# Key loops of a graph transformer layer: two chunks of queries to a PSUM bank, self scores in banks of their own, one-hots turned two groups ahead

**Profile.** How to read it: one execution, slowest core, us unless ns; L and a number is a source line. 1 busy time by engine, 2 the same in 40 slices (tenths; PEclk the granted TensorE clock), 3 DMA queues, 4 the chain that set the end, 5 groups by cost and what they waited for, 6 DMA issues and landing times.

```text
span 5715.9 us, 66344 instructions
## 1 busy us (share of the span) xinstructions
PE 4128.8 (72%) x18955; PEld 3117.4 (55%) x18955; DVE 3168.9 (55%) x6566; ACT 1180.9 (21%) x3658; POOL 3775.6 (66%) x3065
## 2 busy tenths in 40 slices
PE   4446663555976665488697666679999999987775
PEld 3323332333653333355456444468888888766765
DVE  6567777888156665788813688740001000158887
ACT  1112221001222222111121111133300000045553
POOL 4267778888845777888884677787888400037774
PEclk9765656998996666699896788889999999969998
DMA  5689994664227999466521111259966555446665
GB/s 145 222 283 302 303 288 99 137 136 69 1 46 236 310 308 292 100 142 139 95 12 18 26 30 30 28 117 244 234 152 139 130 153 151 131 129 187 189 188 144
DMA packets 677913, 869.34 MB, mean 152 GB/s; under 512 B 273077, under 2 KB 482020, under 8 KB 677432
## 3 DMA queue, kind: packets, MB, share of 16 engines
q0 software_dynamic: 297488, 385.75, 29.6%
q1 hardware_dynamic: 290098, 429.36, 24.9%
q10 hardware_dynamic: 89974, 49.94, 3.0%
HBM read 645.18 MB, written 219.58 MB: 151 GB/s over the span
## 4 chain that ended last, share of the span: by engine, by line
PE 33%; POOL 20%; DVE 16%; issue 13%; DMA 10%; ACT 4%; DVEq 2%; POOLq 1%; SPq 0%; ACTq 0%
POOL arena L736 20%; PE bank L2117 19%; DVE arena L1143 5%; DVE arena L1258 4%; PE bank L2037 3%; PE bank L1847 3%; PE bank L2047 3%; DMA arena<-YT,arena 3%; DMA arena<-KVT,arena 3%; DMA VE<-arena 2%; DMA ATT<-arena 2%; ACT arena L1773 1%; DVEq L438 1%; PE bank L2130 1%; ACT arena L1777 1%
## 5 line engine op out<-in xcount | busy, mean ns | idle before, releaser
L2117 PE MATMUL bank<-arena 128*128 128x256 f32 x5000 | 1103.5, 380 | 7.9 <-DMA arena<-AM 6.4
L736 POOL DMA_INDIRECT arena<-KVT,arena x832 | 823.7, 990 | 362.2 <-issue 246.7
L2117 PEld LDWEIGHTS bank<-arena 128*128 128x128 f32 x5000 | 942.0, 190 | 132.6 <-issue 6.6
L736 POOL DMA_INDIRECT arena<-YT,arena x416 | 453.5, 1090 | 698.3 <-DMA YT<-arena 571.8
L1143 DVE TENSOR_TENSOR arena<-arena,bank 128x273 f32 (+2 forms) x1664 | 716.2, 430 | 231.1 <-DVE arena L1143 202.8
L789 POOL DMA_INDIRECT arena<-ATTR,arena x416 | 654.5, 1573 | 151.6 <-issue 151.6
L773 POOL DMA_INDIRECT ATT<-arena x391 | 669.7, 1713 | 125.8 <-issue 115.1
L759 POOL DMA_INDIRECT sc<-arena x391 | 663.9, 1698 | 126.0 <-issue 115.2
L1943 PE MATMUL bank<-arena 128*128 128x273 f32 x1664 | 447.4, 413 | 284.3 <-DVE arena L1258 282.5
L736 POOL DMA_INDIRECT arena<-X1T,arena x416 | 404.5, 972 | 223.2 <-issue 125.5
L1943 PEld LDWEIGHTS bank<-arena 128*128 128x128 f32 x1664 | 305.0, 193 | 391.9 <-DVE arena L1258 296.2
(11 more groups left out here) (303 smaller groups left out, 6179.8 us busy)
## 6 DMA issues: line engine op xcount, KB each, us to landing
VE<-arena SPq DMA_DIRECT2D x208, 512.0 KB, 5.3
arena<-VE SPq DMA_DIRECT2D x208, 512.0 KB, 3.5
arena<-ATT SPq DMA_DIRECT2D x250, 320.0 KB, 3.3
arena<-AM SPq DMA_DIRECT2D x250, 320.0 KB, 2.9
ATT<-arena POOLq DMA_DIRECT2D x25, 1600.0 KB, 5.8
AM<-arena ACTq DMA_DIRECT2D x125, 192.0 KB, 3.9
AM<-arena ACTq DMA_DIRECT2D x125, 128.0 KB, 3.6
arena<-KVT,arena POOLq DMA_INDIRECT x832, 4.6
```

Of the source, the lines that this page charges most:

```text
L736: GP.indirect_dma_start(out=ring[:, i % n, k, :], out_offset=None, in_=table, in_offset=bass.IndirectOffsetOnAxis(ap=idx[:, 4 * i + k:4 * ...
L2117: mm = P.matmul(bank[j][:, 0:256], left[:, 128 * j:128 * (j + 1)], right[:, u, :], start=(u == 0), stop=(u == W - 1))
```

**Starting point.**

| what | value |
|---|---|
| median of 3 runs | 5718.2 us (5711.06 to 5722.67) |
| the profiled execution | 5717.02 us, span 5715.9 us |
| TensorE busy, weight loads busy | 72%, 55% of the span |
| VectorE, ScalarE, GpSimd busy | 55%, 21%, 66% |
| mean granted clock of TensorE | 0.845 |
| gathers of `KVT` (line 736), both key loops | 832, first at 309.4 us, last at 2279.1 us |
| matmuls of a chunk's queries (lines 1979 to 1981) | 3 x 832, from 331.8 to 2286.3 us |

**Task.**

```python
for l in range(L):                      # L = 2
    xn = _layernorm(h, ln1_g[l], ln1_b[l])
    q = (xn @ wq[l] + bq[l]).reshape(n, H, DH)     # H = 8, DH = 32
    k = (xn @ wk[l] + bk[l]).reshape(n, H, DH)
    v = (xn @ wv[l] + bv[l]).reshape(n, H, DH)
    scores = jnp.einsum('ehd,ehd->eh', q[dst], k[src]) * scale
    m = jax.ops.segment_max(scores, dst, num_segments=n)
    ex = jnp.exp(scores - m[dst])
    ...
```

**Change tried.** The query columns of two chunks now share one bank (columns 0 to 255 and 256 to 511; four banks), and VectorE multiplies two chunks in one instruction, so its multiplications go from four to two in a group. The 8 self scores are summed apart, in columns of banks 6 and 7, so a chunk takes six matmuls, three of 256 columns and three of 8; ScalarE copies the self scores of a group in one instruction in place of four. TensorE signals once for a group, after its 24 matmuls, where it signalled after every second chunk, and it turns the one-hots two groups ahead in place of one.

```diff
@@ VectorE
-                for k in range(4):
-                    if k % 2 == 0:
-                        V.wait_ge(*q_edge(name, 2 * i + k // 2 + 1))
-                    V.tensor_tensor(rows[:, k, :], rows[:, k, :], bank[2 + (4 * i + k) % 6][:, 0:256],
+                V.wait_ge(*q_edge(name, i + 1))
+                for h in range(2):
+                    two = rows[:, 2 * h:2 * h + 2, :]
+                    V.tensor_tensor(two, two, bank[2 + (2 * i + h) % 4].rearrange("p (k f) -> p k f", k=2),
                                     ALU.mult).then_inc(qk.sem, 1)
-                V.wait_ge(*qk(name, 4 * i + 4))
+                V.wait_ge(*qk(name, 2 * i + 2))
@@ ScalarE
             copy_onehot(name, 0)
+            copy_onehot(name, 1)
             for i in range(G):
-                if i + 1 < G:
-                    copy_onehot(name, i + 1)
-                for k in range(4):
-                    S.wait_ge(*qk(name, 4 * i + k + 1))
-                    S.activation(SC[:, 4 * i + k, 8:16], bank[2 + (4 * i + k) % 6][:, 256:264],
-                                 ACT.Copy).then_inc(self_edge.sem, 1)
+                if i + 2 < G:
+                    copy_onehot(name, i + 2)
+                S.wait_ge(*q_edge(name, i + 1))
+                S.activation(SC[:, 4 * i:4 * i + 4, 8:16],
+                             bank[6 + i % 2][:, 0:32].rearrange("p (k h) -> p k h", k=4),
+                             ACT.Copy).then_inc(self_edge.sem, 1)
@@ TensorE
-            turn_onehot(name, 0, OHB16[:, 0, :], ident16)
+            for i in range(2):
+                turn_onehot(name, i, OHB16[:, i, :], ident16)
             for i in range(G):
-                if i + 1 < G:
-                    turn_onehot(name, i + 1, OHB16[:, (i + 1) % 3, :], ident16)
+                if i + 2 < G:
+                    turn_onehot(name, i + 2, OHB16[:, (i + 2) % 3, :], ident16)
                 ws = windows_of(P, regs, wd_i, i)
                 P.wait_ge(*onehot_t(name, i + 1))
+                if i >= 2:
+                    P.wait_ge(*self_edge(name, i - 1))
                 for k in range(4):
-                    b_ = bank[2 + (4 * i + k) % 6]
-                    if 4 * i + k >= 6:
-                        P.wait_ge(*self_edge(name, 4 * i + k - 5))
+                    pair = 2 * i + k // 2
+                    if k % 2 == 0 and pair >= 4:
+                        P.wait_ge(*qk(name, pair - 3))
                     lhs = OHT[:, i % 3, k * 128:(k + 1) * 128]
-                    P.matmul(b_[:, 0:264], lhs, Q3[:, bass.ds(ws[k], 1), 0, :], start=True, stop=False)
-                    P.matmul(b_[:, 0:264], lhs, Q3[:, bass.ds(ws[k], 1), 1, :], start=False, stop=False)
-                    mm = P.matmul(b_[:, 0:264], lhs, QL[:, bass.ds(ws[k], 1), :], start=False, stop=True)
-                    if k % 2:
-                        mm.then_inc(q_edge.sem, 1)
+                    q_ = bank[2 + pair % 4][:, 256 * (k % 2):256 * (k % 2) + 256]
+                    s_ = bank[6 + i % 2][:, 8 * k:8 * k + 8]
+                    w_ = bass.ds(ws[k], 1)
+                    for n, part in enumerate((Q3[:, w_, 0, :], Q3[:, w_, 1, :], QL[:, w_, :])):
+                        P.matmul(q_, lhs, part[:, :, 0:256], start=(n == 0), stop=(n == 2), skip_group_check=True)
+                    for n, part in enumerate((Q3[:, w_, 0, :], Q3[:, w_, 1, :], QL[:, w_, :])):
+                        mm = P.matmul(s_, lhs, part[:, :, 256:264], start=(n == 0), stop=(n == 2), skip_group_check=True)
+                mm.then_inc(q_edge.sem, 1)
```

More of the change, by code:

```diff
@@ L364, in program @@
     onehot_t = Signal(nc, "onehot_t", k0=G, k1=G, l1=G)
-    q_edge = Signal(nc, "q_edge", k0=2 * G, k1=2 * G)
-    qk = Signal(nc, "qk", k0=T, k1=T)
+    q_edge = Signal(nc, "q_edge", k0=G, k1=G)
+    qk = Signal(nc, "qk", k0=2 * G, k1=2 * G)
     scored = Signal(nc, "scored", k0=G, k1=G)
-    self_edge = Signal(nc, "self_edge", k0=T, k1=T)
+    self_edge = Signal(nc, "self_edge", k0=G, k1=G)
     weighed = Signal(nc, "weighed", v0=G, v1=G, l1=G, l3=G)
@@ L1224, in vector_engine @@
             V.wait_ge(*scored(f"k{l}", G))
-            V.wait_ge(*self_edge(f"k{l}", T))
+            V.wait_ge(*self_edge(f"k{l}", G))
             V.tensor_tensor(SP8, blocked(SC[:, :, 0:8]), blocked(SC[:, :, 8:16]), ALU.max).then_inc(scan_in.sem, 1)
@@ L1630, in copy_onehot @@
                 else:
-                    S.wait_ge(*q_edge(name, 2 * (i - 2)))
+                    S.wait_ge(*q_edge(name, i - 2))
             S.activation(OHT[:, i % 3, :], bank[i % 2][:, :], ACT.Copy).then_inc(onehot_t.sem, 1)
```

**Estimate beforehand.** The prediction took the key loops to be bound by GpSimd's gathers, 5.1 us a group, with the change off that path. It summed 5718 - 1 + 3 (later first signals) = 5720 us, within 5704 to 5740 us.

**Effect.** The kernel now needs 7.7% more time.

The changed kernel takes 6154.77 us (6146.43 to 6159.01, 8 runs) against 5715.97 us (5709.86 to 5722.67, 8 runs): a ratio of 1.0768, 95% interval 1.0756 to 1.0780. That is 439 us slower, outside the range that was forecast. The mean granted clock fell from 0.845 to 0.812.

The account below looks back on a forecast made before the run.

Parts of the forecast that it names:

- The key loops are bound by the gathers: Key loops: gathers, their issue and transfers hold 96% of layer 1's chain; GpSimd's issue takes 5.1 us a group.
- What it adds is off it too, if TensorE keeps up: Key loops: with the added matmuls TensorE stays under the gathers' 5.1 us a group on average, with stalls now and then.
- The way to the other side that was named: Key loops: clock stays low, TensorE bounds at 5.6 us a group, about 5820 us; slower by over 0.2%: chance 0.17.
- TensorE's load: TensorE in the key loops: 5.6 us a group at the low clock, about 3.5 us at the high one.
- The 12 added matmuls of 8 columns: TensorE, each group: every one has a weight load, 0.145 us at the low clock, 0.06 us at the high one.
- 0.8 us between groups: TensorE in the key loops: an estimated 0.8 us between groups, part of the 5.6 us a group at the low clock.
- That the granted clock would rise with more work: TensorE in the key loops: granted clock 0.63 at 62% busy expected to rise, keeping a group under 5.1 us on average.
- That the first group of each loop is signalled 1 to 3 us later: Start of each key loop: the first group's signal comes later, 1 to 3 us a layer, entered as +3 us.
- That what the change removes is off the path: Key loops: ScalarE's copies and part of four 0.415 us VectorE products a group become idling; some tenths of a microsecond may return.

**Why the prediction was wrong.**

The forecast was 5720 us, no change; the time was 6155 us.

The cause of the 439 us: with the one-hots turned two groups ahead, TensorE and VectorE work by turns. TensorE's program has the turning of one-hot i+2 ahead of group i's matmuls. VectorE's has the making of one-hot i+2 behind the reduce of group i-1, and that reduce needs the last matmul of group i-1. Followed round, group i's matmuls can't start until group i-1 is multiplied (1.28 us), reduced (1.22 us), one more one-hot is made (0.68 us) and turned (0.61 us), and VectorE can't start on group i until those matmuls end. A traced group took 7.50 us, of which VectorE idled 4.4 us and TensorE 3.3 us, and the key loops grew by 442 us together. With the turning one group ahead, as before, TensorE turns one-hot i+1 ahead of group i's matmuls, and that one was made behind the reduce of group i-2: the same sum is shared by two groups, as an estimate 7.5 / 2 = 3.8 us, below the 5.1 us that the gathers need, and it doesn't show. Two runs show that this is the cause: the changed kernel with the turning put back to one group ahead took 5709.21 us, and with the turning left at two ahead but the one-hots made four ahead in place of three it took 5703.87 us, both against 5705.05 us for the kernel before. The turning two ahead alone, put into the kernel before, cost 206 us.

In the traced turn of the changed kernel the one-hot came behind the reduce (2106.02 us behind 2104.89), and no matmul of the group passed the turning ahead of it (2107.53 us behind 2106.76), though the turned one-hot that these matmuls read had been copied out by ScalarE two turns earlier, by 2093.1 us. The Trainium skill has this as a rule ("PSUM — Partial Sum Buffer", section "Engine vs sequencer instructions"): VectorE's queue is strictly first in, first out, and TensorE's matmuls start in program order. The trace agrees.

Step by step:

- "The key loops are bound by the gathers": right for the kernel before (gathers, issue and transfers were 96% of its chain in layer 1's loop) and for both repaired kernels (in the same loop hardly anything else stood on their chains). In the changed one they were down to 4.7% of issue.
- "What it adds is off it too, if TensorE keeps up", that is, off the path of the gathers: this is the step that failed. It compared TensorE's work in a group with the gathers' 5.1 us, and the changed kernel passes that test: TensorE needs about 4.2 us a group, VectorE 3.2 us in layer 1's loop. What had to be compared as well was the longest ring of waits over the number of groups it spans. The turning of one-hots two groups ahead was given no term and no reason for having none, and no wait was followed from TensorE to VectorE and back. 4.2 + 3.1 us plus signals is the 7.5.
- The way to the other side that was named, a clock that stays low and so TensorE as the bound at 5.6 us a group and 5820 us, had the right sign and the wrong cause: TensorE idled 3.3 us of 7.5. The clock did stay low, and with the turning put back TensorE still was no bound.
- TensorE's load was overpriced. The 12 added matmuls of 8 columns were put at 0.145 us each, read as the time of a weight load at the low clock. In the trace of the changed kernel, at a granted clock of 0.50 (2098 to 2112 us), the first small matmul of a chunk started 0.61 us after the chunk's first large one, and the next chunk 0.16 us after that, so a small one added about 0.05 us. Of the six steps from one chunk to the next in the two groups traced, five took 0.77 to 0.84 us and one 0.94 us. The weight loads run under the matmuls ahead: a triple of them began at 2102.98 us, 0.21 us ahead of its own matmuls, while the large matmuls of 2102.58 to 2103.40 us ran. The Trainium skill says that the next tile's weights load while this tile's matmul runs ("TensorE: Matmul & The Clock Gate", section "Step-by-step: what each phase is for"); the trace agrees. Between the turning and the group's matmuls TensorE idled 0.19 and 0.16 us in the two groups, where 0.8 us between groups had been estimated.
- That the granted clock would rise with more work: it hardly did. With the turning put back, TensorE was busy 75% of the key loops at a granted clock of 0.63 and 0.62, against 62% busy at 0.61 and 0.62 before. It did no harm there, since the added work was smaller than priced. In the changed kernel it was 0.55 in both loops, and no run shows what this lower clock costs by itself.
- That the first group of each loop is signalled 1 to 3 us later: borne out in layer 0 alone. There the first multiplication came at 335.3 us in place of 332.9 us; in layer 1 it came 7.9 us after the loop's first gather in both kernels.
- That what the change removes is off the path: right. With the turning put back the kernel took 5709.21 us against 5705.05 us, a ratio of 1.0005 (0.9995 to 1.0014), so the rest of the change, its shared banks and fewer VectorE and ScalarE instructions, is worth nothing that these runs can tell.

What of the 439 us belongs to which part follows from the runs, once the ring binds: 206 us for the ring alone, with the old matmuls and signals; 129 us for the single signal a group, which keeps VectorE from multiplying the first two chunks while TensorE is at the last two (with a signal for each two chunks the changed kernel took 6014.92 us). The other 1.0542 - 1.0356 = 0.0186 of 5716 us, 106 us, is all the rest of the change: the split matmuls, the shared banks and the wider multiplications. Most of it is likely the longer run of matmuls, as an estimate 4 x 0.79 - 12 x 0.22 = 0.52 us a group, times 208 groups 108 us; that was not run by itself. Without the turning two ahead the single signal and the added matmuls together cost nothing that can be told from the noise (5709.21 against 5705.05 us).

**What to carry to other kernels.**

Before an operation is moved earlier on one engine, follow its input round: who makes it, behind what in that engine's order, and what that waits for. A group takes no less than the busiest engine's work and no less than each ring of waits divided by the groups that it spans; here, where the consumer (the turning) was moved one group earlier, its producer (the making) had to move as well. The sign of such a ring in a profile is two engines that each idle with the other as releaser, with no engine and no DMA queue near full.

**What the runs showed of the hardware.**

Matmuls of 8 columns behind ones of 256 with the same weights added 0.05 us each at a granted clock of 0.50 in the chunk shown (0.16 us for three), though each had a weight load of 0.13 us of its own (0.39 us for three). And with a TensorE busy 75% of the key loops in place of 62% the granted clock was 0.63 and 0.62 against 0.61 and 0.62. In the changed kernel, where TensorE and VectorE took turns, it was 0.54 in a stretch with TensorE 52% busy.
